# Side chains a chunk ahead, the down product first, and own tiles for the last chunk, in a recurrent block with a quantized feed-forward layer

**Profiler page.** How to read it: one execution, slowest core, us unless ns; L and a number is a source line. 1 busy time by engine, 2 the same in 40 slices (tenths; PEclk the granted TensorE clock), 3 DMA queues, 4 the chain that set the end, 5 groups by cost and what they waited for, 6 DMA issues and landing times.

```text
span 563.3 us, 6410 instructions
## 1 busy us (share of the span) xinstructions
PE 399.8 (71%) x1543; PEld 260.9 (46%) x1543; DVE 460.3 (82%) x1747; ACT 282.8 (50%) x453; POOL 353.8 (63%) x282
## 2 busy tenths in 40 slices
PE   0789669639495899479965998489826972785195
PEld 0345345335354655355544565356524651465184
DVE  2702998999998979998999799999997999988501
ACT  1545462654257826684568438664736243325113
POOL 2250153889557947896598829891989398627220
PEclk9998869959686789878986789589968575556556
DMA  5139326491039402861177105910593020102221
GB/s 157 37 56 179 67 58 127 65 188 37 2 75 178 94 0 43 150 155 19 26 137 175 28 1 106 221 19 2 98 188 62 1 64 32 19 0 65 49 51 43
DMA packets 188377, 43.26 MB, mean 77 GB/s; under 512 B 171634, under 2 KB 186036, under 8 KB 188340
## 3 DMA queue, kind: packets, MB, share of 16 engines
q1 hardware_dynamic: 179988, 39.05, 35.4%
q10 hardware_dynamic: 8352, 3.80, 2.5%
HBM read 23.44 MB, written 19.40 MB: 76 GB/s over the span
## 4 chain that ended last, share of the span: by engine, by line
DVE 25%; PE 23%; POOL 16%; DMA 11%; issue 8%; ACT 4%; SPq 1%; POOLq 0%; DVEq 0%; ACTq 0%
DMA LB<-z_scratch 9%; PE PJ L1343 4%; PE GATE_B L1376 3%; DVE MP L1149 3%; DVE S L1171 3%; DVE D_B L1161 3%; DVE D_B L1154 3%; POOL PQ L475 2%; DMA reads_scratch<-RO 2%; PE UP_B L1403 2%; DVE VP L1112 2%; POOL HID L434 2%; PE PJ L1338 2%; DVE HID L1032 2%; DVE D_B L1119 2%
## 5 line engine op out<-in xcount | busy, mean ns | idle before, releaser
L1343 PE MATMUL PJ<-XNT,w_tap 128*128 128x464 f32 (+1 forms) x144 | 79.6, 648 | 0.0
L475 POOL TENSOR_TENSOR PQ<-S,Q 128x2048 f32<-128x2048 f32 (+4 forms) x25 | 74.2, 2983 | 8.4 <-DVE S L1179 8.4
L1171 DVE SCALAR_TENSOR_TENSOR S<-S,GA,D_B 128x64 f32<-128x64 f32 x256 | 59.3, 273 | 0.0
L1112 DVE TENSOR_TENSOR VP<-LB,D_B 128x48 f32<-128x48 f32 x256 | 57.9, 226 | 0.0
L1149 DVE TENSOR_TENSOR MP<-S,K_B 128x256 f32<-128x256 f32 x128 | 53.6, 419 | 4.1
L565 POOL TENSOR_TENSOR SM<-SM,GG 128x512 f32<-128x512 f32 x7 | 8.9, 1270 | 75.1 <-DVE SM L1091 75.1
L1161 DVE TENSOR_TENSOR D_B<-K_B,DT 128x256 f32<-128x256 f32 x128 | 54.2, 423 | 1.5
L1154 DVE TENSOR_REDUCE D_B<-MP 128x32 f32<-128x256 f32 x128 | 53.5, 418 | 0.0
L1119 DVE TENSOR_REDUCE D_B<-VP 128x16 f32<-128x48 f32 x256 | 51.9, 203 | 0.0
L1328 PE MATMUL PJ<-ident,XN 128*128 128x128 f32 x32 | 8.3, 412 | 58.8 <-ACT XN L672 58.8
L711 ACT ACTIVATE Z<-PJ,conv_bias 128x512 f32<-128x512 f32 (+1 forms) x24 | 16.4, 685 | 61.6 <-PE PJ L1343 61.6
(11 more groups left out here) (196 smaller groups left out, 1139.0 us busy)
## 6 DMA issues: line engine op xcount, KB each, us to landing
z_scratch<-Z SPq DMA_DIRECT2D x16, 768.0 KB, 7.3
LB<-z_scratch SPq DMA_DIRECT2D x16, 768.0 KB, 6.8
OC<-reads_scratch SPq DMA_DIRECT2D x16, 256.0 KB, 3.3
X<-hidden_in ACTq DMA_DIRECT2D x32, 64.0 KB, 2.0
reads_scratch<-VH SPq DMA_DIRECT2D x8, 256.0 KB, 3.9
reads_scratch<-RO SPq DMA_DIRECT2D x8, 256.0 KB, 2.7
XR<-hidden_in SPq DMA_DIRECT2D x32, 64.0 KB, 4.0
out_dram<-SM ACTq DMA_DIRECT2D x26, 64.0 KB, 2.5
```

Of the source, the lines that this page charges most:

```text
L475: g.tensor_tensor(PQ[x][:, m0:m1, :, 0:HD].rearrange("q m (h j) i -> q (m h) j i", j=HD), S[:, slot:slot + n].rearrange("q m h j i -> q (m ...
L1112: v.tensor_tensor(VP[:, :, :].rearrange("q (g e) f -> q g e f", e=2), LB[p][:, :, 3:6, t].rearrange("q (g e) f -> q g e f", e=2), bcast(VR ...
L1171: ins = v.scalar_tensor_tensor(S[:, new, hl].rearrange("q j i -> q (j i)"), S[:, slot, hl].rearrange("q j i -> q (j i)"), GA[p][:, hl, m:m ...
L1343: ins = mm(o[:, :, back:], w, XNT[p][:, :, 0:CT - back], start=False, stop=(j == TAPS - 2))
```

**Old kernel.**

- time, median of 3: 566.08 us (563.9 to 566.58)
- profiled execution: 565.06 us, span 563.3 us
- TensorE matmul (PE) busy: 399.8 us (71%)
- VectorE (DVE) busy: 460.3 us (82%)
- ScalarE (ACT) busy: 282.8 us (50%)
- GpSimd (POOL) busy: 353.8 us (63%)
- mean granted TensorE clock: 0.774 of full speed

**Computes.**

```python
def _forward(hidden, ...):                       # hidden: layer-normed x, (16, 256, 128)
    ctrl = hidden @ W_ctrl + b_ctrl              # update gate, angle, candidate, q, k, v, alpha, beta, output gate
    q = heads(_dwconv_silu(q_in, qconv_w))       # 4 taps over time; k and v alike
    q = q * jax.lax.rsqrt(jnp.sum(q * q, axis=-1, keepdims=True) + 1e-12)     # k alike
    ...
    def step(carry, x):
        vec, St = carry
        vp = jnp.einsum('bpi,pij->bpj', vec.reshape(b, D // 2, 2), W_block)
        rot = ...                                # vp turned by the angle
        vec_new = u * rot + r * c
        pred = jnp.einsum('bhij,bhi->bhj', St, kt)
        delta = vt - pred
        S_new = at[..., None, None] * St + bt[..., None, None] * (kt[..., :, None] * delta[..., None, :])
        read = jnp.einsum('bhij,bhi->bhj', S_new, qt)
        return ((vec_new, S_new), (vec_new, read))
    _, (vec_states, reads) = jax.lax.scan(step, (vec0, S0), xs)
    m = _rmsnorm(reads, rms_m_w).reshape(b, s, D)
    vread = _rmsnorm(vec_states, rms_v_w)
    return (jnp.concatenate([m, vread], axis=-1) @ W_out + b_out) * sigmoid(og_in)

def ffn(x):                                      # each fp4_linear rounds its input in blocks of 16 to an FP4 grid
    h = silu(fp4_linear(x, w_gate)) * fp4_linear(x, w_up)
    return fp4_linear(h, w_down)

xn = _layernorm(x)
out = x + attn(xn) * silu(ffn(xn))
```

**Patch.** Work on x (layer norm, rounding) and the key norms begins one chunk earlier than before. To this end q and k go through the scratch apart from v, and their load is issued a chunk earlier. The down product of the chunk before now comes right after the first gate and up product; h of every chunk is rounded by GpSimd in the same chunk. The convolution reads one tile that holds the last three steps of the chunk before, so that it takes four matmuls where it took seven, and ScalarE fills that tile. The two bias products of four matmuls each become one matmul of 512 columns. The last two chunks get tiles and banks that nothing else uses then; the last chunk's down product runs inside the chunk, 12 of its 16 pair steps (before: 10) have their reads multiplied before the scan ends, and VectorE norms its last reads. The first chunk also does the x and key work of the second, in lists of its own for every engine. The output store of the middle chunks and the loads of x move from ScalarE's queue to SyncE's.

```diff
-EARLY = 10
+EARLY = 12
...
 def sums_bank(c):
-    return GATE_B if is_chunk(c, NC - 2) else UP_B if is_chunk(c, NC - 1) else O_B
+    return PJ[1] if c == NC - 2 else GATE_B if c == NC - 1 else O_B
+def sum_tile(c):
+    return YA if c == NC - 1 else SM
+def residual_tile(c):
+    return YN[:, :].rearrange("q (g d) -> q g d", g=NG) if c == NC - 1 else XR[:, :, :]
+def vec_tile(c):
+    return CAND if c == NC - 1 else V2
+def vec_bank(c):
+    return PJ[0] if c == NC - 2 else O_B
...
# SyncE: q and k go through scratch apart from v
+def load_qk(ch):
+    (k, p), c = ch, num(ch)
+    sp.wait_ge(zqk_st, 16 * c + 16)
+    if past(c - 1):
+        sp.wait_ge(s["prepb"], PREP * (c - 2) + 2)
+    sp.dma_start(LB[p][:, :, 0:2, :].rearrange("q l n t -> q l (n t)"),
+                 z_qk(p).rearrange("b (h l) n t -> (b h) l (n t)", l=LO)).then_inc(lb_qk[p], 16)
...
# SyncE, body
+    load_v(nxt)
     load_rest(nxt)
+    load_x(nxt3)
     load_residual(prv2)
     relay_vec(prv)
-    store_qkv(nxt2)
+    store_qk(nxt2)
+    store_v(nxt2)
+    load_qk(nxt2)
...
# GpSimd, middle chunks
-    reads_odd(prv)
-    x_scaled(ch)
-    x_round(ch)
-    h_round(prv)
-    reads_even(prv)
-    angle_rest(nxt2)
-    prepb_norm(pool, g.tensor_tensor, nxt)
-    finish(prv2)
-    prepb_pair(pool, g.tensor_tensor, nxt)
-    reads_norm(prv)
-    ret_cand(nxt2)
-    h_scaled(ch)
-    rotations(nxt2)
-    gates(prv)
+    reads_odd(prv)
+    reads_even(prv)
+    x_scaled(nxt)
+    prepb_norm(pool, g.tensor_tensor, nxt)
+    gates(prv)
+    angle_rest(nxt2)
+    prepb_pair(pool, g.tensor_tensor, nxt)
+    x_round(nxt)
+    h_scaled(ch)
+    h_round(ch)
+    reads_norm(prv)
+    ret_cand(nxt2)
+    rotations(nxt2)
+    finish(prv2)
...
# GpSimd, last chunk
+    reads_odd(prv)
+    reads_even(prv)
+    gates(prv)
+    h_scaled(ch)
+    finish(prv2)
+    reads_norm(prv)
+    h_round(ch)
+    early_odd(ch)
+    early_even(ch)
...
# ScalarE: the normed x is copied twice, the second time behind the last 3 steps of the chunk before
 def copy_xnt(ch):
-    a.activation(XNT[p][:, :, :], PJ[0][:, :].rearrange("q (b t) -> q b t", t=CT), ACT.Copy)\
-        .then_inc(s["pj_evac"], 1)
+    src = PJ[0][:, :].rearrange("q (b t) -> q b t", t=CT)
+    a.activation(XNT[p][:, :, :], src, ACT.Copy)
+    if past(c):
+        act.wait_ge(s["pj_done"], 10 * (c - 1) + 6)
+        a.activation(XC[:, :, 0:BACK], XNT[1 - p][:, :, CT - BACK:], ACT.Copy)
+    a.activation(XC[:, :, BACK:], src, ACT.Copy).then_inc(s["pj_evac"], 1)
...
# VectorE, middle chunks: what is done between the two halves of pair step m
+    if m == 0:
+        inv_norms(nxt)
+    elif m == 2:
+        x_scale(nxt)
+    elif m == 3:
+        reads_reduce(prv, 1)
+    elif m == 5 and has(c, 2):
+        angle_round(nxt2)
+    elif m == 6:
+        reads_reduce(prv, 0)
+    elif m == 7:
+        pair_dots(nxt)
+    elif m == 9:
+        h_scale(ch)
+    elif m == 10 and has(c, -2):
+        vec_inv(prv2)
+    elif m == 11 and has(c, 3):
+        ln_stats(nxt3)
+        dve.wait_ge(s["ln_stats"], NG * num(nxt3) + NG)
+        ln_aggregate(nxt3)
+    elif m == 12 and has(c, -2):
+        final_sum(prv2)
+    elif m == 13:
+        reads_inv(prv)
+        if has(c, 3):
+            ln_inverse(nxt3)
+    if m in (1, 4, 6, 8):
+        h_mul(ch, (1, 4, 6, 8).index(m))
...
# VectorE, after the last pair step
     reads_reduce(last, 1, EARLY, NM)
     reads_reduce(last, 0, EARLY, NM)
-    h_round(last)
-    vec_inv(last2)
-    reads_inv(last)
     final_sum(last2)
+    reads_inv(last)
+    reads_norm_last(last)
     vec_inv(last)
     final_sum(last)
     finish_last(last)
...
# TensorE: the convolution
-    mm(o, w_tap[:, u - 3, TAPS - 1, :], XNT[p][:, :, :], start=True, stop=False)
-    for j in range(TAPS - 1):
-        back, w = TAPS - 1 - j, w_tap[:, u - 3, j, :]
-        if not first:
-            mm(o[:, :, 0:back], w, XNT[1 - p][:, :, CT - back:], start=False, stop=False)
-        ins = mm(o[:, :, back:], w, XNT[p][:, :, 0:CT - back], start=False, stop=(j == TAPS - 2))
+    for j in range(TAPS):
+        ins = mm(o, w_tap[:, u - 3, j, :], XC[:, :, j:j + CT], start=(j == 0), stop=(j == TAPS - 1))
...
# TensorE, middle chunks
+    gate_up(ch, 0)
+    transpose_xn(nxt2)
+    for t in range(NG + 1):
+        down(prv, t)
+    gate_up(ch, 1)
+    for n in range(3):
+        project(nxt2, *TURNS[n])
+    gate_up(ch, 2)
+    project(nxt2, *TURNS[3])
+    gate_up(ch, 3)
+    project(nxt2, *TURNS[4])
+    final_vec(prv2)
+    reads_meansq(prv)
+    project(nxt2, *TURNS[5])
+    project(nxt2, *TURNS[6])
+    transpose_xq(nxt)
+    final_reads(prv2)
+    rotate(nxt2)
+    out_gate(nxt)
+    sumsq(nxt2)
...
# TensorE, last chunk
+    gate_up(ch, 0)
+    for t in range(NG + 1):
+        down(prv, t)
+    for t in range(1, NG):
+        gate_up(ch, t)
+    final_vec(prv2)
+    reads_meansq(prv)
+    final_reads(prv2)
+    final_vec(prv)
+    final_reads(prv)
+    for t in range(NG + 1):
+        down(ch, t)
...
# TensorE, after
     reads_meansq(last)
-    pe.wait_ge(s["sm"], NC - 1)
-    final_reads((NC // 2 - 1, 0))
-    for t in range(NG + 1):
-        down(last, t)
     final_vec(last)
-    pe.wait_ge(s["sm"], NC)
     final_reads(last)
```

More of the change, by code:

```diff
@@ L99, in build @@
         GL = sb("GL", [128, 512])
-        GG = sb("GG", [128, 512])
+        GG = [sb(f"GG{p}", [128, 512]) for p in range(2)]
         V2, SM = sb("V2", [128, 512]), sb("SM", [128, 512])
@@ L288, in load_residual, with load_x @@
             def load_residual(ch):
+                c, steps = num(ch), steps_of(sp, ch)
+                if c == NC - 1:
+                    sp.wait_ge(s["f_ready"], NC)
+                    sp.wait_ge(xr_in, 64 * c)
+                else:
+                    sp.wait_ge(s["out_ready"], c + 1)
+                dst = residual_tile(c)
+                for l in range(4):
+                    sp.dma_start(dst[l * CT:(l + 1) * CT, :, :], hid_g[l, steps, :, :]).then_inc(xr_in, 16)
+            def load_x(ch):
@@ new lines, in store_qk, with store_v @@
+                sp.dma_start(z_qk(p).rearrange("b c n t -> c n b t"),
+                             Z[:, 0:2, :].rearrange("c n (b t) -> c n b t", t=CT)).then_inc(zqk_st, 16)
+            def store_v(ch):
+                (k, p), c = ch, num(ch)
+                sp.wait_ge(s["pj_evac"], 8 * c + 6)
+                if past(k):
+                    sp.wait_ge(lb_v[p], 16 * k)
+                sp.dma_start(z_v(p).rearrange("b c t -> c b t"),
+                             Z[:, 2, :].rearrange("c (b t) -> c b t", t=CT)).then_inc(zv_st, 16)
@@ L389, in before @@
                 sp.dma_start(wq_src[:, 768:NWQ], wffn_down).then_inc(wf_in, 16)
-                store_qkv((0, 0))
-                load_qkv((0, 0))
+                store_qk((0, 0))
+                store_v((0, 0))
+                load_qk((0, 0))
+                load_v((0, 0))
                 store_rest((0, 0))
                 load_rest((0, 0))
+                store_qk((0, 1))
+                store_v((0, 1))
+                load_qk((0, 1))
             def body(ch, c):
[L396 to L400, removed]
+                nxt, nxt2, nxt3, prv, prv2 = move(ch, 1), move(ch, 2), move(ch, 3), move(ch, -1), move(ch, -2)
                 if c == 0:
@@ L409, in body @@
                 if has(c, 2):
-                    store_qkv(nxt2)
+                    store_qk(nxt2)
+                    store_v(nxt2)
+                    load_qk(nxt2)
+                if c == NC - 1:
+                    store_out(sp, prv2, range(4))
+                    load_residual(prv)
+                    load_residual(ch)
                 if has(c, -1):
-                    relay_reads(prv)
+                    store_reads(prv)
+                    load_reads(prv)
                 if has(c, 2):
                     store_rest(nxt2)
+                if has(c, -2) and c != NC - 1:
+                    store_out(sp, prv2, range(4))
             def after():
                 last = (NC // 2 - 1, 1)
-                load_residual((NC // 2 - 1, 0))
                 relay_vec(last)
-                relay_reads(last)
+                store_reads(last)
+                load_reads(last)
                 store_out(sp, (NC // 2 - 1, 0), range(4))
-                load_residual(last)
                 store_out(sp, last, range(2, 4))
@@ L639, in after @@
                 late_reads(last)
-                reads_norm(last)
+                gates(last)
                 finish((NC // 2 - 1, 0))
-                gates(last)
             run_chunks(pool, before, body, after)
@@ L883, in body @@
             def body(ch, c):
-                nxt, nxt2, prv, prv2 = move(ch, 1), move(ch, 2), move(ch, -1), move(ch, -2)
+                nxt, nxt2, nxt3, prv, prv2 = move(ch, 1), move(ch, 2), move(ch, 3), move(ch, -1), move(ch, -2)
                 if c == 0:
@@ L925, in body @@
-                if c != NC - 1:
-                    silu_gate(ch, 3)
-                if has(c, -1):
```

(239 more changed lines are left out.)

351 lines of the change are left out of this document (150 added, 201 removed).

**After the run.** New time over old: 1.0513, so slower.

| | before | after |
|---|---|---|
| time, median | 565.4 us (563.9 to 566.58) | 594.25 us (592.86 to 596.02) |
| ratio, 95% interval | | 1.0513 (1.0473 to 1.0554): slower |
| span of the profile | 563.3 us | 591.1 us |
| set-up, to the first chunk's key copy | 60.8 us | 58.0 us |
| the eight chunks of the scan | 461.8 us | 509.7 us |

A chunk is counted from VectorE's copy of its first keys into the bank K_B to that of the next chunk. The end became 17.3 us shorter and set-up 2.8 us; the scan became 47.9 us longer. 47.9 - 17.3 - 2.8 = 27.8 us, the difference of the spans.

What follows compares the result with a forecast made beforehand. The prediction took VectorE, busy 82% of the span, to bound the kernel where the change acts. Savings of 5 (key norms), 4 (gate products), 9 (end) and 1 (set-up), less 1 (GpSimd), made 18 us, so 548 us, range 533 to 561.

Steps and rivals of the forecast that it cites:

- The key norms, "begun a chunk ahead": VectorE's roughly 5 us of waits on key norms in the chunks leave the path after an earlier q and k load: 5 us saved.
- Gate products, 4 of 13 us saved: VectorE's 13 us of waits in the chunks: earlier requests and the down product ahead balance shorter conv projections, 4 us saved.
- The strongest other way (587 us): Gate products wait behind the down product, 5 us more in each of six middle chunks: 587 us; slower had chance 0.08.
- The end, from the scan's last copy on, 9 us saved: After the scan: rounding and down product move inside the last chunk, with banks of their own; 32 us for 41.
- Set-up, 1 us saved: Before the first chunk: the smaller load gains perhaps 1 us.
- GpSimd's longer last chunk, 1 us lost: In the last chunk, GpSimd's longer work may give 1 us back.
- The sum, 18 us: Whole kernel: the predicted savings less the loss, 5 + 4 + 9 + 1 - 1 = 18 us, so 548 us.

**Why the prediction was wrong.**

The prediction was 548 us (533 to 561), faster; measured were 594.25, slower.

**Main cause.** In the middle chunks ScalarE writes the layer-normed x of the chunk three ahead before a block of other work: the gate activations, the rotation, the output gate, and the key norms' squares, sums and root. These writes need an inverse that VectorE makes only at pair step 13 of 16. ScalarE runs its list in order, so finished work stood still behind them for 4.7 us in one chunk and 9.0 in three, and the key norms and the first gate product, which VectorE wants at steps 0 and 1 of the next chunk, came 8 to 10 us late. VectorE thus waited for ScalarE and TensorE, which waited for VectorE, in each of the four chunks that write a normed x: a loop through three queues. Where no chunk three ahead is left, the next chunk began without the wait. With these writes moved to the end of ScalarE's list, and nothing else changed, the kernel took 561.3 us, 32.9 less, and 0.8% under the time before the change (within 2%, so no clear gain).

**Second cause.** On ScalarE the scaling of the vector product and the root of the read norm stood behind two offset activations of h that wait for GpSimd, and the output sum waited 5 to 6 us in each of five chunks, 27.1 us, a cost for which the prediction had no term. With scaling and root ahead of the offsets as well, the waits fell to 2.8 us and the time from 561.3 to 544.6 us.

Point by point:

- *The key norms, "begun a chunk ahead", leave the path: 5 us saved.* This is the step that failed. The key norms' waits in the chunks rose from 5.1 to 39.4 us. The prediction looked at where the work was given up (behind a late load) and not at the place it got: the norms' sums became the last entries of TensorE's and ScalarE's lists of one chunk and were asked for at the first step of the next. "A chunk ahead" in the program was no time ahead in the queues. The load was indeed no longer in the way: with the squares and sums put ahead of the gate activations the norms came in time.
- *Gate products, 4 of 13 us saved.* Their waits fell to 3.6 us, by 9.7. But as soon as the norms were asked for three steps later, the gate products waited 43.3 us: the norms' waits had covered theirs. An idle time named after one operand says which came last, not what would be gained by having it.
- *The strongest other way (587 us): gate products wait behind the down product, 5 us in each of six chunks.* The time was near, the mechanism was another. The first gate product, asked for at step 1, does not come behind the down product but behind the late block of the chunk before.
- *The end, from the scan's last copy on, 9 us saved.* The mechanism was right and the size too small: 40.7 us became 23.4, 17.3 saved.
- *Set-up, 1 us saved.* It was 2.8 us.
- *GpSimd's longer last chunk, 1 us lost.* The last chunk took 57.2 us, 2.4 less than before.
- *The sum, 18 us.* With both places in ScalarE's queue mended the change takes 544.6 us, 21 below before. That this is near 18 is partly luck: against before, that kernel's end is 16.3 us shorter, where 9 was forecast, and its first two chunks are 14.0 us longer, for which there was no term. What the sum lacked most was the wait that closes around the chunk: no term of it follows one chunk's way through all queues.

Two plausible repairs did nothing and are worth as much: the norms asked for three steps later (593.4 us) and the norms made sooner inside the block (593.2 us), each measured once. In both the wait moved to the next customer of the same late block. Moving the sum to step 15 gave 580.4 us alone, and nothing (563.9 for 561.3 us) once the loop was cut, since the sum then held the bank that the next output gate needs.

What is left open: the first two chunks take 4.1 and 10.1 us more than before (56.5 and 64.2 us), and much the same with both moves in ScalarE's queue. In the first, VectorE has 2.6 us more work. In the second it has 2.0 us more work and 7.4 us of waits where it had none of over 1 us: 2.5 on key norms, 2.2 on products of the reads from GpSimd, 2.7 on a gate product. The first chunk now rounds its own h and does the second's key work; what in this makes the second's operands late was not tried.

**What to carry to other kernels.**

When work is moved a chunk ahead, follow one chunk through all queues, from the engine that sets the pace back to itself, and add up the loop: a list entry that waits for a late step of that engine belongs behind everything that engine needs next. If a wait moves to another operand when its demand is put off, the lateness lies ahead of both; look for the first entry of the queue that waited while work behind it was ready. Bank and tile reuse can close the same loop, so a consumer put off is a buffer held longer.

**What the runs showed of the hardware.**

The granted TensorE clock was lower where VectorE waited for the block: 0.75 of full speed in chunks 2 to 4 of the changed kernel, 0.86 and 0.80 in chunks 3 and 4 before, and again 0.86 and 0.80 with the writes of the normed x moved to the end of ScalarE's list. Windows of chunk 3 (from and to, us, then busy time of PE, PEld (weight loads), DVE, ACT and POOL, granted clock, DMA share, GB/s), after the change and with that one move:

```profile
248.10:315.50 67.40, 47.51 (x165) 27.21 (x164) 53.38 (x214) 28.44 (x52) 45.58 (x35) 0.75 0.41 77
```

```profile
240.60:299.70 59.10, 43.77 (x167) 24.92 (x165) 53.28 (x213) 28.98 (x54) 45.51 (x36) 0.86 0.46 87
```

VectorE is busy 53.3 to 53.4 us in both, in 59.1 or 67.4 us, and TensorE has nearly the same number of matmuls. In the changed kernel TensorE stands still for 8.4 to 8.6 us before the rotation in four chunks, waiting for ScalarE. Behind one such pause the output gate ran at the lower of the clock's two levels (1.2 GHz), eight matmuls in 2.02 us; behind another they ran at the full 2.4 GHz, in 1.10 us:

```profile
317.80:321.90 4.10, 4.05 (x11) 2.25 (x10) 0.00 (x0) 0.61 (x2) 3.28 (x2) 0.50 0.00 0
...
387.30:389.50 2.20, 2.12 (x10) 1.17 (x10) 0.00 (x0) 0.64 (x2) 1.45 (x1) 1.00 0.00 0
```

So the pause that the loop makes may also lengthen the block that closes it; that it does is not shown, since the level differs behind pauses of the same length. How much of the 32.9 us this is, no run separates. An estimate from the traces: from the copy of the rounded x to the end of the norms' root, the block took 62.8 us over the four chunks of the changed kernel that write a normed x, and 55.5 us with that one move, so some 7 of the 32.9 us lie in a shorter block and the rest in its earlier start.
